# A language-model tower: a new order of the stages on every engine, and the weight preparation spread over three engines

### Which function is being tuned?

```python
h = take(fake_quantize_tcfp8(table), x)          # blocks of 32, scale = absmax / 448
y = layernorm(h)
q, k, v = split(y @ W_qkv, 3)                    # 3 x 256
q, k = relu(rmsnorm(q, qn_w)), relu(rmsnorm(k, kn_w))     # 16 heads of 16
kv = einsum('bhnd,bhne->bhde', k, v)
o = einsum('bhnd,bhde->bhne', q, kv) / (einsum('bhnd,bhd->bhn', q, k.sum(2)) + 1e-6)
h = h + o @ W_out + b_out
z = layernorm(h)
h = h + (silu(z @ wg.T) * (z @ wu.T)) @ wd.T     # hidden width 768, weights int / 127
```

### Which lines change?

Each engine's `step` calls the same stages in another order and with other group offsets. The preparation of the weights leaves the stages of group 0 and gets places of its own. The new orders are given as lists: `name-k` works on group `g = s - k` (on VectorE the offsets count from 34, which shifts nothing), and pairs in brackets name the tile or the hidden pair.

The diff, cut to the loads, the weights and the order on TensorE:

```diff
-            sp.dma_start(bias_row[:, :], b_out.partition_broadcast(P)).then_inc(small_landed, 16)
             sp.dma_start(wqkv_f[:, :, :], w_qkv.rearrange("(c p) n -> p c n", p=P)).then_inc(wqkv_landed, 16)
+            sp.dma_start(bias_row[:, :], b_out.partition_broadcast(P)).then_inc(bias_landed, 16)
             for t in range(TILES):
                 sp.wait_ge(rows_landed[t][0], 16)
...
+            def sign_weights():     # gpsimd
+                pool.wait_ge(wqkv_landed, 16)
+                pool.wait_ge(set_dve, 2)
+                for c in range(C):
+                    pool.tensor_tensor(wqkv_f[:, c, 0:2 * D], wqkv_f[:, c, 0:2 * D],
+                                       sign_row[:, :, :].rearrange("p a d -> p (a d)"), ALU.mult).then_inc(wqkv_scaled, 1)
...
             def high_weights():     # scalar
-                for c in range(C):
-                    act.wait_ge(wqkv_scaled, 2 * c + 2)
-                    act.activation(wqkv_h[:, c, :], wqkv_f[:, c, :], ACT.Copy).then_inc(wqkv_high, 1)
+                act.wait_ge(wqkv_landed, 16)
+                act.activation(wqkv_h[:, :, 2 * D:3 * D], wqkv_f[:, :, 2 * D:3 * D], ACT.Copy,
+                               scale=W_SCALE).then_inc(wqkv_high, 1)
+                act.wait_ge(wqkv_scaled, C)
+                act.activation(wqkv_h[:, :, 0:2 * D], wqkv_f[:, :, 0:2 * D], ACT.Copy).then_inc(wqkv_high, 1)
...
             def step(s):            # tensor
+                g = s - 5
+                if live(g):
+                    down(g, 0)
+                g = s
+                if live(g):
+                    project_q(g)
                 g = s - 1
                 if live(g):
                     attend(g, 0)
+                    attend(g, 1)
...
+                g = s
+                if live(g):
+                    project_kv(g, 1)
+                g = s - 4
+                if live(g):
+                    up(g, 2)
                 g = s - 3
                 if live(g):
                     gate(g, 0)
-                    up(g, 0)
...
                 if live(g):
-                    kv_product(g, 1)
-                    kv_product(g, 0)
+                    kv_product(g, 0)
+                    kv_product(g, 1)
+                g = s - 1
+                if live(g):
+                    project_out(g)
...
-            for s in range(NG + 4):
+            for s in range(NG + 5):
                 step(s)
```

More of the change, by code:

```diff
@@ L148, in lm_tower @@
         ps_d = ps("ps_d", [P, TILES, D])
-        small_landed = sem("small_landed")
+        norms_landed = sem("norms_landed")
+        bias_landed = sem("bias_landed")
         wqkv_landed = sem("wqkv_landed")
         wout_landed = sem("wout_landed")
-        ffn_landed = sem("ffn_landed")
+        gate_landed = sem("gate_landed")
+        up_landed = sem("up_landed")
+        down_landed = sem("down_landed")
         idx_landed = sem("idx_landed")
@@ L162, in lm_tower @@
         masks_ready = sem("masks_ready")
-        ffn_w_ready = sem("ffn_w_ready")
+        gate_ready = sem("gate_ready")
+        up_ready = sem("up_ready")
+        down_ready = sem("down_ready")
         idx_staged = sem("idx_staged")
@@ L268, in _ @@
             sp.dma_start(wout_f[:, :, :], w_out.rearrange("(c p) n -> p c n", p=P)).then_inc(wout_landed, 16)
-            sp.dma_start(gate_i[:, :, :], w_gate.rearrange("(c p) n -> p c n", p=P)).then_inc(ffn_landed, 16)
-            sp.dma_start(up_i[:, :, :], w_up.rearrange("(c p) n -> p c n", p=P)).then_inc(ffn_landed, 16)
-            sp.dma_start(down_i[:, :, :], w_down.rearrange("(j p) n -> p j n", p=P)).then_inc(ffn_landed, 16)
+            sp.dma_start(gate_i[:, :, :], w_gate.rearrange("(c p) n -> p c n", p=P)).then_inc(gate_landed, 16)
+            sp.dma_start(up_i[:, :, :], w_up.rearrange("(c p) n -> p c n", p=P)).then_inc(up_landed, 16)
+            sp.dma_start(down_i[:, :, :], w_down.rearrange("(j p) n -> p j n", p=P)).then_inc(down_landed, 16)
             def turn_x(g):
@@ L309, in step @@
                     store(g)
+                g = s - 4
+                if live(g):
+                    turn_y(g)
                 g = s - 2
@@ L422, in step @@
             def step(s):
-                g = s - 7
+                g = s - 3
                 if live(g):
+                    scale_rows(g)
+                g = s - 8
+                if live(g):
+                    variance_2(g)
                     rstd_2(g)
+                g = s - 11
+                if live(g):
+                    hidden_low(g, 2)
+                g = s - 6
+                if live(g):
+                    key_variance(g)
+                    key_rstd(g)
+                g = s - 10
+                if live(g):
+                    hidden_low(g, 0)
+                if s == 4:
+                    sign_weights()
+                g = s - 6
+                if live(g):
+                    query_eps(g)
                 g = s - 4
@@ L434, in step @@
                 if live(g):
-                    gather(g, 0)
-                g = s - 9
+                    gather(g, 1)
+                g = s - 10
                 if live(g):
[L438 to L445, removed]
+                    hidden_low(g, 1)
                 g = s - 1
                 if live(g):
[L448 to L451, removed]
+                    gather(g, 0)
                 g = s
@@ L460, in step @@
                     row_values(g)
[L461 to L468, removed]
+            for s in range(NG + 11):
                 step(s)
@@ L473, in high_weights, with high_out_weights, gate_weights, up_weights @@
             def high_weights():
-                for c in range(C):
-                    act.wait_ge(wqkv_scaled, 2 * c + 2)
-                    act.activation(wqkv_h[:, c, :], wqkv_f[:, c, :], ACT.Copy).then_inc(wqkv_high, 1)
+                act.wait_ge(wqkv_landed, 16)
[3 more added lines that the diff above has]
+                act.activation(wqkv_h[:, :, 0:2 * D], wqkv_f[:, :, 0:2 * D], ACT.Copy).then_inc(wqkv_high, 1)
+            def high_out_weights():
                 act.wait_ge(wout_landed, 16)
                 act.activation(wout_h[:, :, :], wout_f[:, :, :], ACT.Copy, scale=W_SCALE).then_inc(wout_high, 1)
[L480 to L484, removed]
+            def gate_weights():
+                act.wait_ge(gate_landed, 16)
+                act.activation(gate_w[:, :, :], gate_i[:, :, :], ACT.Copy).then_inc(gate_ready, 1)
+            def up_weights():
+                act.wait_ge(up_landed, 16)
+                act.activation(up_w[:, :, :], up_i[:, :, :], ACT.Copy).then_inc(up_ready, 1)
+            def down_weights():
+                act.wait_ge(down_landed, 16)
+                act.activation(down_w[:, :, :], down_i[:, :, :], ACT.Copy).then_inc(down_ready, 1)
             def magic_number(g):
@@ L578, in step @@
             def step(s):
+                g = s - 8
+                if live(g):
+                    hidden_high(g, 2)
+                g = s - 4
+                if live(g):
+                    o_high(g)
+                g = s - 7
+                if live(g):
+                    gate_silu(g, 2)
                 g = s - 3
@@ L592, in step @@
                 if live(g):
-                    value(g, 1)
+                    key_square(g, 0)
+                    key_square(g, 1)
+                    key_relu(g, 1)
+                if s == 2:
+                    high_out_weights()
+                if s == 4:
+                    gate_weights()
+                g = s - 5
+                if live(g):
+                    norm_2(g)
                 g = s - 6
                 if live(g):
-                    gate_silu(g, 2)
+                    gate_silu(g, 0)
                 g = s - 3
@@ L599, in step @@
                     value(g, 0)
-                    query_square(g)
-                    query_relu(g)
+                    value(g, 1)
+                g = s - 5
+                if live(g):
+                    y_high(g)
+                if s == 4:
+                    down_weights()
+                if s == 2:
+                    high_weights()
                 g = s - 6
                 if live(g):
+                    gate_silu(g, 1)
+                g = s - 7
+                if live(g):
                     hidden_high(g, 1)
[L605 to L610, removed]
                 g = s
@@ L613, in step @@
                     magic_number(g)
[L614 to L617, removed]
+                if s == 3:
+                    up_weights()
                 g = s - 1
@@ L620, in step @@
                     norm_1(g)
+                    x_high(g)
                 g = s - 2
                 if live(g):
[L623 to L632, removed]
+                    query_square(g)
+                    query_relu(g)
+            for s in range(NG + 8):
                 step(s)
@@ L642, in chain @@
                 dve.wait_ge(set_dve, done[0])
-            dve.wait_ge(small_landed, 64)
```

(152 more changed lines are left out.)

54 lines of the change are left out of this document (4 added, 50 removed).

### Where does the old version spend its time?

One profiled execution on the slowest core, in us unless ns is written; L12 is line 12 of the kernel. 1 busy time (PEld: TensorE's weight loads), 2 busy tenths in 40 slices (PEclk: granted clock), 3 DMA queues, 4 the chain that ended last, 5 costly groups with the idle time before them and its releaser, 6 DMA issues.

```text
span 1104.3 us, 25934 instructions
## 1 busy us (share of the span) xinstructions
PE 1002.8 (91%) x8192; PEld 820.3 (74%) x8192; DVE 770.8 (70%) x1936; ACT 671.5 (61%) x1544; POOL 836.0 (76%) x1036
## 2 busy tenths in 40 slices
PE   0679999999999999999999999999999999999998
PEld 0357777777777877877777777777777777777776
DVE  4467777777777777777777777777777777777653
ACT  2546765665666676576566566656657657656653
POOL 6458777877887887877787788788787787777644
PEclk9889999999999999999999999999999999999999
DMA  5223433433433433343343343343334334334222
GB/s 178 50 57 67 93 67 83 96 72 75 94 73 83 87 80 75 88 92 70 80 96 73 75 94 73 82 87 79 77 87 92 67 83 97 70 75 87 60 57 66
DMA packets 229030, 89.44 MB, mean 81 GB/s; under 512 B 206112, under 2 KB 224032, under 8 KB 228896
## 3 DMA queue, kind: packets, MB, share of 16 engines
q1 hardware_dynamic: 222752, 71.01, 30.6%
q0 software_dynamic: 6144, 16.79, 5.5%
HBM read 20.65 MB, written 16.78 MB: 34 GB/s over the span
## 4 chain that ended last, share of the span: by engine, by line
POOL 52%; issue 39%; PE 5%; DMA 1%; POOLq 1%; DVE 1%; ACT 0%; ACTq 0%; DVEq 0%; SPq 0%
POOL hid_l L419 14%; POOL raw L351 10%; POOL xs L361 5%; POOL q_eps L396 4%; POOL rstd L379 4%; POOL rstd L406 4%; POOL y_hl L412 3%; POOL k_var L383 3%; POOL h L368 2%; POOL var L373 1%; POOL var L400 1%; POOL v_aug L390 1%; DMA raw<-table,idx_now 1%; POOL idx_now L345 1%; PE ps_d L1048 1%
## 5 line engine op out<-in xcount | busy, mean ns | idle before, releaser
L850 DVE SCALAR_TENSOR_TENSOR hid<-ps_u,sg 128x512 f32<-128x512 f32 x192 | 132.0, 687 | 192.9 <-ACT sg L570 186.7
L419 POOL TENSOR_TENSOR hid_l<-hid,hid_h 128x512 f16<-128x512 f32 x192 | 222.1, 1158 | 53.7 <-ACT hid_h L576 51.8
L547 ACT ACTIVATE o_hl<-ps_o 128x512 f16<-128x512 f32 x64 | 38.2, 597 | 305.7 <-DVE ps_o L799 305.7
L1019 PE MATMUL ps_g<-y_t,gate_w 128*128 128x256 f16 x1536 | 199.0, 273 | 2.8 <-ACT sg L570 2.8
L1019 PE MATMUL ps_u<-y_t,up_w 128*128 128x256 f16 x1536 | 199.0, 273 | 0.0
L1048 PE MATMUL ps_d<-down_w,hid_h 128*128 128x256 f16 x768 | 177.8, 272 | 1.3 <-POOL hid_l L419 1.3
L1048 PE MATMUL ps_d<-down_w,hid_l 128*128 128x256 f16 x768 | 177.8, 272 | 0.0
L1019 PEld LDWEIGHTS ps_g<-y_t,gate_w 128*128 128x128 f16 x1536 | 149.9, 98 | 34.4 <-issue 4.4
L1019 PEld LDWEIGHTS ps_u<-y_t,up_w 128*128 128x128 f16 x1536 | 150.1, 98 | 17.9 <-issue 0.5
L351 POOL DMA_INDIRECT raw<-table,idx_now x128 | 135.3, 1057 | 24.2 <-issue 22.9
L977 PE MATMUL ps_k<-v_aug,k_relu 128*128 128x129 f32 x512 | 73.5, 287 | 59.9 <-ACT v_aug L526 59.9
(11 more groups left out here) (91 smaller groups left out, 2336.7 us busy)
## 6 DMA issues: line engine op xcount, KB each, us to landing
out<-result SPq DMA_DIRECT2D x64, 256.0 KB, 2.4
raw<-table,idx_now POOLq DMA_INDIRECT x128, 3.9
x_t<-x_hl SPq DMA_TRANSPOSE x64, 3.1
o_t<-o_hl SPq DMA_TRANSPOSE x64, 3.0
y_t<-y_hl SPq DMA_TRANSPOSE x64, 4.0
wqkv_f<-w_qkv SPq DMA_DIRECT2D x1, 768.0 KB, 7.8
gate_i<-w_gate SPq DMA_DIRECT2D x1, 768.0 KB, 4.4
up_i<-w_up SPq DMA_DIRECT2D x1, 768.0 KB, 6.2
```

Of the source, the lines that this page charges most:

```text
L419: pool.tensor_tensor(hid_l[:, 2 * p:2 * p + 2, :], hid[:, p, :, :], hid_h[:, 2 * p:2 * p + 2, :], ALU.subtract).then_inc(hl_done, 1)
L850: dve.scalar_tensor_tensor(hid[:, p, :, :], ps_u[:, :, :], 0.5 / INT8, sg[:, n % 2, :, :], ALU.mult, ALU.mult).then_inc(hid_done, 1)
L1019: last = pe.matmul(dst[:, j, :], w[:, c, cols], y[:, half, c, :, :].rearrange("p t d -> p (t d)"), start=(half == 0 and j == 0 and c == 0) ...
```

### How fast was the old version?

| | |
|---|---|
| time, median of 3 runs | 1105.74 us (1105.52 to 1105.78) |
| the profiled execution's own time | 1106.28 us |
| its span, first to last instruction | 1104.3 us |
| TensorE (PE) matmuls busy | 1002.8 us, 91% |
| TensorE weight loads (PEld) busy | 820.3 us, 74% |
| GpSimd (POOL) busy | 836.0 us, 76% |
| VectorE (DVE) busy | 770.8 us, 70% |
| ScalarE (ACT) busy | 671.5 us, 61% |
| DMA, mean share of 16 engines | 31% + 5% |

### What happened to the run time?

Slower: a run takes 3.4% more time than it did.

The changed kernel takes 1142.68 us (median of 4 runs, 1142.41 to 1142.94), the kernel before 1105.63 us beside it. The ratio is 1.0337, with a 95% interval of 1.0319 to 1.0355: the kernel is 37 us slower. The spans are 1140.5 us and 1104.3 us.

A forecast was written before the change was run, and what follows sets the result against it. The prediction took TensorE as nearly the limit in the steady part, held up by a wait due to order. It summed 1105.7 - 51 + 6 + 2 = about 1062 us, with a range of 1047 to 1090 us.

The forecast's parts named there:

- TensorE is nearly the limit: Steady part: key-value products of neighbouring groups stand 15.49 us apart near the end, matmuls back to back, against about 16.3 mid-run.
- the 0.8 us of waiting before the product of keys and values: Mid-run, TensorE waits 0.8 us per group for the scaled values; the wait comes from order, which the change alters.
- 64 groups x 0.8 us = 51 us: Whole run: if TensorE becomes the only limit, its wait in every group goes, saving 51 us.
- Walking through the new lists: All engines' new orders, with trace durations: slack at each hand-over, smallest around VectorE's kv_out and residual_1 before attend.
- New bubbles of 0.1 us per group: Some new short bubbles expected in each group, adding about 6 us in all.
- Two us more for filling and draining: Run's ends: one more TensorE pipeline step, and weights passing through GpSimd before the first norm's end, add 2 us.
- The way to the other side: VectorE and GpSimd lock into a longer loop, residual_1 delaying attend: 0.3 us more per group, about 1127 us; slower: 0.14.

The follow-up runs named there:

- both edits: The changed kernel with the first norm's offset as two one-input tensor_scalar operations and block_scale moved behind residual_1 on VectorE: 1031.34 us, ratio 0.9331.

### Why was the prediction wrong?

The forecast was 1062 us and the time is 1142.68 us.

The main cause: in the new order two small VectorE operations in front of the first residual run into GpSimd's work and are held for it, the block scale for 1.13 us in place of 0.16 and the offset of the first norm for 1.82 us in place of 0.16. They lie in a loop: attend, TensorE's products up to the last product of down, the second residual, and VectorE's run of operations to the first residual, for which the next attend waits. That makes the period 17.26 us, where TensorE alone needs 15.26 us. With nothing changed but the form of the block scale, so that it isn't held (it leaves out the floor under the scale), the kernel took 1032.7 us. With nothing changed but GpSimd's order, its subtraction put in front of the gather, it took 1071.1 us.

- **TensorE is nearly the limit, and the 0.8 us of waiting before the product of keys and values can go.** Right. That wait is gone in the changed kernel. TensorE's own work came out as 15.26 us per group, a little less than the 15.49 read from the end of the run before. That reading is too long by 0.16 us for the way in which the chain counts the second start, and by 0.07 us for a product that comes behind a wait. That the wait came from the order alone was not shown: it lies behind two GpSimd operations on two numbers each, the key variance and the value scale, that take 0.63 and 1.10 us before, beside the bias addition and the low part of x on VectorE, and 0.20 and 0.69 us in the changed kernel. These 0.84 us are about the whole wait. No run changed them in the kernel before, so the share of the order stays open.
- **64 groups x 0.8 us = 51 us are to be won.** Right in kind, and too small. A wait costs TensorE 0.23 us more than its row shows: the matmul before it has a record 0.16 us longer than the distance to the next (0.27 against 0.11 us), and the product behind it needs 0.97 us in place of 0.90 to the next operation. With it the periods add up: 15.26 + 0.81 + 0.23 = 16.30 us before, 15.26 + 1.77 + 0.23 = 17.26 us after, and 15.26 + 0.43 + 0.23 = 15.92 us with the subtraction put first, where 15.93 was measured. So 1.04 us per group could go, 67 us in 64 groups. With the first residual placed in front of the offset the period was 15.26 us and the time 1032.5 us, 73 us under the kernel before, and below the stated range.
- **Walking through the new lists with durations from the trace gives slack at each hand-over.** This is the step that failed. The durations of VectorE were taken as its own, but they hold only for what GpSimd does at that moment in the old order. The row of the key variance, read for its place behind a subtraction, already looked like such a hold: 0.65 us for two numbers, ending 0.04 us behind VectorE's bias addition. The 2.6 us of holds, 0.97 for the scale and 1.66 for the offset, are more than the slack in front of attend, which the walk had already found to be the smallest. Of the 2.6 us, 1.77 us show as TensorE's wait in front of attend.
- **New bubbles of 0.1 us per group, 6 us in all.** Mis-sized by that step: one bubble of 1.77 us per group in the even stretch, which costs 2.0 us. The period could have fallen by 1.04 us and rose from 16.32 to 17.26 us, and that cost 50.5 us in 54 groups.
- **Two us more for filling and draining.** Wrong in sign, with little weight. The second residual of the first group starts at 102.2 us in both kernels, though the pipeline is one step longer and the weights pass through GpSimd. The end, behind group 54, is 14.3 us shorter. About 3 us of this come from the four groups in which the holds stop, 61.7 us in place of 64.7. The last five intervals give 12.4 us: 40.3 us in place of 52.6, and the same 40.3 us with the first residual placed in front of the offset. That TensorE has less left to do there, as it works one group further ahead in the new order, is the likely reason; no run tested it.
- **The way to the other side: VectorE and GpSimd lock into a longer loop, the first residual delays attend, 0.3 us more per group, 1127 us.** The right wait, and the only one of TensorE in the even stretch. It was given a chance of 0.14, and its size was 0.94 us more per group. Its reason wasn't seen: VectorE isn't too full, it was busy 877.3 us there and 892.3 us in the kernel of 1032.5 us. It is held.

A single hold can't be subtracted here. Giving the offset a one-input form brought it from 1.82 to 0.32 us and the kernel only to 1137.3 us, as the next two-input operation, in the same moment, was held for 2.11 us instead. Taking the scale's hold away brought 110 us, more than its own 0.97 us per group (52 us in 54 groups), for that hold made VectorE late for the moment between two GpSimd operations in which the offset can pass. The kernel with the scale moved behind the first residual (1032.6 us) and the one with both edits (1031.3 us) have the same period.

### What carries over to other kernels?

When an order is judged from the durations of another order, the durations of VectorE operations with two SBUF inputs, of a plain tensor_scalar like the block scale, and of GpSimd's operations aren't constants: lay the new neighbours on the other engine beside them. A short operation that takes many times its usual time, and ends just as a GpSimd operation ends, is held; the chain of waits books that time as VectorE's work. Put what another engine waits for in front of such operations, or give them a form that isn't held, and then read the timeline again, for the hold may pass to the next operation. A hold costs nothing where the critical loop doesn't pass, or has room for it: the kernel with the highest VectorE busy time here, 900.0 us, is among the fastest. When a wait is removed, look in the timeline at what it costs in distance between operations, not only at its own row.

### What did the runs show of the hardware?

- The hold goes both ways. GpSimd's gather takes 1.07 us in the changed kernel where VectorE runs a product from PSUM beside it, and 1.40 us with the block scale moved, where `shifted` began 0.22 us before it. (`shifted` and `grid` are the two rounding steps on VectorE, each with two SBUF inputs.) The copy of the indices takes 0.50 us beside `grid` in the changed kernel, ending 0.04 us behind it, and 0.18 us before.
- The form and the size of an operation decided here. Beside the low part of y, the plain tensor_scalar on 16 numbers took 1.13 us, its form with an accumulator 0.16 us, and in the kernel with both edits two plain ones on one number each 0.32 us together.
- Whether a gather by itself holds a two-input operation is less plain than the first timeline looks. The offset began 0.58 us before the end of a gather and ran only behind the subtraction that follows 0.04 us later. But `grid` began 0.34 us into a gather in the kernel before and 0.56 us into one in the kernel with the first residual moved, took its usual 0.68 and 0.64 us, and was over by the gather's end; with the subtraction put first it began 0.26 us before a gather's end, with the next operation 0.30 us away, and took 0.62 us. What was held had the subtraction right behind the gather each time. The Trainium skill's page "SBUF — State Buffer", section "Who interferes with whom", infers that a tensor_tensor and the writing of descriptors do not meet on the ports; `grid`, a scalar_tensor_tensor, passing through two gathers fits that. What holds an operation in the last 0.6 us of a gather is not shown; the profile gives GpSimd's spans only roughly.
- The held operation doesn't always come next. Between the low part of y and the gather lie 0.17 us, and with the scale moved the offset passed there in 0.42 us, ending 0.03 us behind the low part. Between the gather and the subtraction lie 0.04 us, and both `shift` and `shifted` lost to the subtraction and waited for its 1.17 us as well. That the length of the gap decides was only argued; no run changed it.
